# A two-layer graph attention kernel: one group in thirteen, instead of one in five, summed through a weighted adjacency

### Which function is being tuned?

```python
def _L0_gnn_ref(x, r_h, src, dst, W, Wr, Att, Loop):
    n = x.shape[0]
    h = x
    for l in range(W.shape[0]):          # 2 layers
        hh = h @ W[l]
        rh = r_h @ Wr[l]
        hs = hh[src]
        a = Att[l]
        d = hh.shape[1]
        e = hs @ a[:d] + (hh @ a[d:2 * d])[dst] + rh @ a[2 * d:]
        e = jnp.where(e > 0, e, NEG_SLOPE * e)
        alpha = _segment_softmax(e, dst, n)
        msg = alpha[:, None] * (hs + rh)
        agg = jax.ops.segment_sum(msg, dst, num_segments=n)
        h = jax.nn.relu(agg + hh @ Loop[l])
    return h

x = _layernorm(x + _L0_gnn_ref(x, edge_attr_128, src, dst, W, Wr, Att, Loop), axis=-1)
```

### What does the change do?

Of the 64 groups of a layer, 60 are gathered and 4 are dense (before, 52 and 12). A turn has 12 slots instead of 4; the ring of buffers keeps its four places and is gone round three times in a turn. The pieces of a dense group are laid out anew over the 12 slots: it is still scored in one turn, and it is built, multiplied and closed in the next, so the last dense group of a layer closes inside the last turn and no longer behind it. The cut diff, with TensorE's part:

```diff
+SLOTS = 12
 def split(groups):
-    turns = (groups + RING + 1) // (RING + 1)
-    return turns, groups - RING * turns
+    turns = (groups + 1) // (SLOTS + 1)
+    dense = groups - SLOTS * turns
+    assert dense == turns - 1
+    return turns, dense
...
+        def slots_of(turn):
+
+            return [(step, step % RING, SLOTS // RING * turn + step // RING) for step in range(SLOTS)]
+
+
+        DROP_AT, ALPHA_AT, ADD_AT, WINDOW_AT, PICKS_AT, HOTS_AT, SCORE_AT = 0, 1, 4, 5, 6, 7, 8
+        WEIGH_AT = {1: (0, 5), 2: (5, 10), 3: (10, K)}
         Z_PARTS = ((0, 7), (7, K))
-        BUILDS = {0: {"rows": (0, 1), "summed": (2, 3), "end": (4,)},
-                  1: {"features": (5, 6), "rows": (7, 8), "summed": (9, 10), "end": (11, 12)}}
-        SUMMED = {2: {"features": (0, 8), "rows": (8, 12), "summed": (12, 20), "end": (20, 26)},
-                  3: {"features": (26, 32), "rows": (32, 36), "summed": (36, 44), "end": (44, BLOCKS)}}
+        BUILDS = {1: {"rows": (0,), "turned": (1, 2)}, 2: {"rows": (3,), "turned": (4, 5)},
+                  3: {"rows": (6,), "turned": (7, 8)}, 4: {"rows": (9,), "turned": (10,)},
+                  5: {"rows": (11,), "turned": (12,)}}
+        SUMMED = {6: {"rows": (0, 6), "turned": (6, 16)}, 7: {"rows": (16, 22), "turned": (22, 32)},
+                  8: {"rows": (32, 38), "turned": (38, BLOCKS)}}
+        PARTS_AT, MEANS_AT, RESULT_AT = 9, 10, 11
...
                             ins.then_inc(summed_up, 1)
-                            fill("summed")
                             if has_after:
                                 back_to_columns(after, n + 1)
...
+                            fill("turned")
                             if has_window:
-                                turn_window(l, window_turn, window_slot, n + 2, has_before)
+                                turn_window(l, window_round, window_slot, n + 2, has_before)
                             if has_after:
                                 peak_rise(after, n + 1, False)
...
                     turns(pe, body)
-                    m = (l + 1) * GD
-                    T.matmul(ps_cols_d[:, 3:4], last_to_first[:], peak_prev[:], start=True, stop=True).then_inc(last_peak_ready, 1)
                     turn_means((l + 1) * GS, (l + 1) * GS)
-                    turn_parts(m)
                     next_features(l, RING - 1, (l + 1) * GS)
-                    place_parts(m, False)
-                    pe.wait_ge(joined_made, l + 1)
-                    pe.wait_ge(held_sums_made, l + 1)
-                    T.matmul(ps_sum_d[:, 0:S_COLS], joined[:], held_sums[:], start=False, stop=True).then_inc(summed_up_d, 1)
-                    turn_dense_means(m)
-                    dense_features(l, m, window_t_held, m)
```

More of the change, by code:

```diff
@@ L68, in gnn_program @@
     GS = G - GD
+    ROUNDS = GS // RING
     FULL_TILES = E // P
@@ L476, in uses @@
         def uses(l, turn):
-            return l * TURNS + turn + 1
+            return l * ROUNDS + turn + 1
         TILE_STEPS = ("dst_float", "rider", "part", "raw", "score", "spread_score", "spread_dst", "lay_out", "other_pen",
@@ L525, in turns @@
             body(1, "second")
-            body(2, "third")
-            with eng.Fori(3, TURNS - 1) as turn:
+            with eng.Fori(2, TURNS - 1) as turn:
                 body(turn, "middle")
@@ L616, in body @@
                     def body(turn, kind):
-                        for slot in range(RING):
-                            if kind == "first" and l == 0:
+                        for step, slot, r in slots_of(turn):
+                            if kind == "first" and l == 0 and step < RING:
                                 continue
-                            n = l * GS + RING * turn + slot + 1
+                            n = l * GS + RING * r + slot + 1
                             pool.wait_ge(summed_up, n - RING)
-                            pool.wait_ge(idx_loaded[slot], 16 * uses(l, turn))
+                            pool.wait_ge(idx_loaded[slot], 16 * uses(l, r))
                             pool.sem_inc(passed, 1)
@@ L822, in body @@
                     def body(turn, kind):
-                        for slot in range(RING):
-                            i = RING * turn + slot
+                        ours, built = turn, turn - 1
+                        of_ours, of_built = l * GD + turn + 1, l * GD + turn
+                        for step, slot, r in slots_of(turn):
+                            i = RING * r + slot
                             n = l * GS + i + 1
-                            d, m = turn - 1, l * GD + turn
-                            if kind != "first":
+                            if not (kind == "first" and step < RING):
                                 sp.wait_ge(summed_up, n - RING)
@@ L830, in body @@
                                 load_edges(GD + i, slot)
[L831 to L836, removed]
                                 load_masks(GD + i, slot)
-                                if slot == 3:
-                                    load_alpha(d, m)
                             elif l == 0:
                                 load_masks(GD + i, slot)
-                            load_window(l, i, slot, n)
[L843 to L851, removed]
+                            if step == 0 and building(kind):
+                                store_alpha(built, of_built)
+                            if step == 1 and building(kind):
+                                load_alpha(built, of_built)
+                            if step == 4 and scoring(kind):
+                                load_dense_rows(l, ours, of_ours)
+                            if step == 10 and scoring(kind):
+                                load_dense_edges(ours, of_ours)
+                            load_window(l, i, slot, n)
+                            if step == 11 and building(kind) and l == L - 1:
+                                load_residual(built)
+                            if step == 4 and kind in ("middle", "last"):
+                                store_dense(l, turn - 2, of_built - 1)
+                            if kind == "first" and step == RING - 1:
+                                if l == 0:
+                                    store_features()
+                                else:
+                                    load_table_again()
                     turns(sp, body)
@@ L1355, in body @@
                         first, last = kind == "first", kind == "last"
[L1356 to L1362, removed]
+                        ours, built = turn, turn - 1
+                        of_ours, of_built = l * GD + turn + 1, l * GD + turn
+                        for step, slot, r in slots_of(turn):
+                            n = l * GS + RING * r + slot + 1
+                            has_before = not (first and step == 0)
+                            has_after = not (last and step == SLOTS - 1)
+                            before = step_on(slot, r, -1)
                             late = has_before and l == L - 1
-                            builds = BUILDS.get(slot, {}) if building(kind) else {}
+                            builds = BUILDS.get(step, {}) if building(kind) else {}
                             def after_part():
                                 carried_drop(n, slot % 2)
-                                if slot == 0 and building(kind):
+                                if step == ALPHA_AT and building(kind):
                                     take_alpha(of_built)
                                 cell_factors(built, of_built, builds.get("rows", ()))
-                                if slot == 2 and closing(kind):
-                                    dense_result(l, closed, of_closed, n - 2)
+                                if step == RESULT_AT and building(kind):
+                                    dense_result(l, built, of_built, n - 2)
                             def after_fused():
-                                if slot == 3 and scoring(kind):
+                                if step == SCORE_AT and scoring(kind):
                                     dense_parts(l, ours, of_ours, n + 1)
@@ L1392, in body @@
                                 inverse_total(n - 1, 1 - slot % 2)
-                            if slot == 0 and building(kind):
+                            if step == DROP_AT and building(kind):
                                 dense_drop(of_built)
[L1395 to L1399, removed]
@@ L1400, in body @@
-                            if slot == 2 and scoring(kind):
+                            if step == PARTS_AT and building(kind):
+                                places(built, of_built)
+                                if last:
+                                    join(l)
+                            if step == MEANS_AT and building(kind):
+                                dense_inverse(of_built)
+                            if step == PICKS_AT and scoring(kind):
```

(146 more changed lines are left out.)

110 lines of the change are left out of this document (41 added, 69 removed).

### What did one profiled run look like?

How to read it: one execution, slowest core, us unless ns; L and a number is a source line. 1 busy time by engine, 2 the same in 40 slices (tenths; PEclk the granted TensorE clock), 3 DMA queues, 4 the chain that set the end, 5 groups by cost and what they waited for, 6 DMA issues and landing times.

```text
span 2710.6 us, 48667 instructions
## 1 busy us (share of the span) xinstructions
PE 2218.5 (82%) x11539; PEld 1708.7 (63%) x11539; DVE 1690.2 (62%) x8757; ACT 1026.4 (38%) x3349; POOL 1311.2 (48%) x1374
## 2 busy tenths in 40 slices
PE   1788888888888888888946987978978878878878
PEld 1557666666666666667734756756757657656667
DVE  7666656656656656666446666656666666666654
ACT  0243442443443443433422443533433433533524
POOL 7455455455454454454167554444444545545440
PEclk9788998988988989989978988989988988989989
DMA  8433333333333333333254433433333423424420
GB/s 199 103 96 92 103 81 92 101 81 92 99 84 91 95 89 91 89 95 89 53 138 113 111 83 93 108 80 92 97 91 82 109 75 96 111 64 109 107 65 11
DMA packets 348188, 253.99 MB, mean 94 GB/s; under 512 B 48591, under 2 KB 323149, under 8 KB 347981
## 3 DMA queue, kind: packets, MB, share of 16 engines
q1 hardware_dynamic: 304717, 162.65, 22.3%
q0 software_dynamic: 43264, 89.36, 14.7%
HBM read 239.92 MB, written 11.96 MB: 93 GB/s over the span
## 4 chain that ended last, share of the span: by engine, by line
PE 61%; DVE 20%; issue 8%; DMA 3%; ACT 3%; POOL 2%; SPq 1%; DVEq 1%; ACTq 0%; POOLq 0%
PE ps_sum L1651 17%; PE spare L1746 8%; PE spare L1721 8%; PE spare L1724 7%; DVE product L1225 4%; DVE planes L1053 3%; DVE product L1089 3%; PE spare L1734 3%; PE spare L1674 3%; DMA alpha_table<-alpha_d 2%; PE ps_chain L1634 2%; POOL planes L598 2%; DVE hot_edges L1210 2%; PE ps_sum L1660 2%; PE ps_chain L1627 1%
## 5 line engine op out<-in xcount | busy, mean ns | idle before, releaser
L598 POOL DMA_INDIRECT planes<-hidden,src_idx x676 | 649.7, 961 | 692.4 <-issue 365.4
L598 POOL DMA_INDIRECT planes<-features,src_idx x624 | 605.1, 970 | 618.7 <-issue 369.3
L1651 PE MATMUL ps_sum<-planes 128*128 128x260 f32 x2704 | 754.2, 420 | 32.6 <-ACT planes L1970 30.3
L1651 PEld LDWEIGHTS ps_sum<-planes 128*128 128x128 f32 x2704 | 529.4, 209 | 165.4 <-ACT planes L1970 71.3
L1089 DVE CUSTOM_DVE_ANT_0 product<-planes,ps_vec 128x256 f32<-128x256 f32 x1352 | 477.3, 416 | 18.3 <-DVE planes L1053 9.0
L1970 ACT ACTIVATE planes<-planes,alpha 128x128 f32<-128x128 f32 x1352 | 430.6, 395 | 3.4
L1746 PE MATMUL spare<-cells,table 128*128 128x156 f32 x2352 | 378.9, 316 | 0.0
L1746 PEld LDWEIGHTS spare<-cells,table 128*128 128x128 f32 x2352 | 358.4, 207 | 4.9
L1133 DVE SCALAR_TENSOR_TENSOR peak_b<-head_pen,ps_chain,peak_a 128x13 f32<-128x13 f32 (+1 forms) x104 | 24.8, 238 | 521.3 <-PE ps_chain L1634 516.8
L1934 ACT ACTIVATE window_t<-ps_turns 128x128 f32<-128x128 f32 x104 | 28.6, 275 | 740.6 <-PE ps_turns L1592 740.6
L1721 PE MATMUL spare<-keyed,aimed 128*128 128x300 f32 x624 | 249.5, 485 | 67.5 <-DVE keyed L1285 53.4
(11 more groups left out here) (312 smaller groups left out, 2918.2 us busy)
## 6 DMA issues: line engine op xcount, KB each, us to landing
planes<-edge_attr SPq DMA_DIRECT2D x104, 832.0 KB, 5.8
src_row<-row_table SPq DMA_DIRECT2D x24, 832.0 KB
hot_edges<-edge_attr SPq DMA_DIRECT2D x24, 832.0 KB
planes<-hidden,src_idx POOLq DMA_INDIRECT x676
planes<-features,src_idx POOLq DMA_INDIRECT x624
hidden<-result SPq DMA_DIRECT2D x52, 64.5 KB, 1.7
window<-x SPq DMA_DIRECT2D x52, 64.0 KB, 2.0
window<-hidden SPq DMA_DIRECT2D x52, 64.0 KB, 1.9
```

The source lines that it names most:

```text
L598: nc.gpsimd.indirect_dma_start(planes[:, X_OF[slot], t, 0:width], None, what[0:N, :], bass.IndirectOffsetOnAxis(ap=src_idx[:, slot, t:t + ...
L1651: ins = T.matmul(ps_sum[b][:, 0:S_COLS], planes[:, HOT_OF[slot], t, 0:D], added_of(slot, t), start=t == 0, stop=alone and t == K - 1)
```

### How fast was the old version?

| what | value |
| --- | --- |
| time, median of 3 runs | 2708.35 us |
| the profiled execution: its own time / its span | 2712.4 us / 2710.6 us |
| mean granted TensorE clock (share of full speed) | 0.893 |
| busy share: PE / PEld / DVE / ACT / POOL | 82% / 63% / 62% / 38% / 48% |
| chain that ended last, by engine | PE 61%; DVE 20%; issue 8%; DMA 3%; ACT 3% |
| first matmul of a gathered group starts at | 71.9 us |
| longest wait of POOL, at the change of layers | 72.5 us |
| gathered groups / dense groups, both layers | 104 / 24 |

### Did it help?

Change in run time: -20.3%.

The kernel after the change takes 2158.72 us (median of 4 runs, 2149.26 to 2169.39), the kernel before 2710.48 us beside it (4 runs). The ratio is 0.797, with a 95% interval of 0.793 to 0.801: 551.8 us are gone, where the forecast was 2430 us in a range of 2340 to 2560 us. The profiled execution of the kernel after has a span of 2167.6 us.

What follows compares the result with a forecast made beforehand. TensorE and its loop with VectorE were taken to bound the slots. 120 slots (2016 us), 8 dense groups (252 us) and start and change of layers (144 us) summed to 2412 us, raised to 2430 us, range 2340 to 2560 us.

Steps and rivals of the forecast that it cites:

- The direction: Whole kernel: faster by over 0.2% at 0.88, within 0.2% at 0.03, slower at 0.09.
- TensorE and its loop with VectorE: All slots: said to bound them, with TensorE busy for 82% of the span.
- the price of a gathered slot: A plain slot, without dense work: put at 16.8 us; 120 of them make 2016 us.
- 144 us for the ends: Start (71.9 us) and change of layers (72.5 us), said to stay at 144 us together.
- The 16.2 us under it: Gathered group's part of a 23.8 us slot, after taking off dense scores, rows and columns.
- The 0.6 us on top, for gaps: Plain slot: put at 16.8 us over the 16.2 us read, since neither loop would run without gaps.
- the 16.1 us that 13 gathers take on GpSimd: GpSimd in a slot: 0.94 us per gather and 0.30 us between, nearly the same as the 16.2 us.
- The price of a dense group: Dense group's addition to its turn: 98.7 - 67.2 = 31.5 us; 8 of them make 252 us.
- 18 us that were added for unevenness: Added to the 2412 us sum for uneven slots and gathers nearly without a pause, giving 2430 us.
- spreading would not make a dense group dearer: Dense group spread over 12 slots: should not add more than 31.5 us.
- The feared way to a slower kernel: TensorE waits in every slot and gets a lower clock: plain slots 20.5 us, 2764 us in all; slower had 0.09.

### Why the prediction missed the size of the gain

The main cause of the gain is the exchange of groups itself: a dense group costs some 44 to 46 us and a gathered one less than 14 us, and the change exchanges 16 of the one for 16 of the other. With the dense groups left out (and 7 of the 13 gathers of a group issued), the kernel before takes 1665 us and the kernel after 1795 us. So the 24 dense groups cost 1045 us, 43.5 us each, and the 8 remaining ones 364 us, 45.5 us each (42.6 with 7 of 13 gathers on both sides): 681 us less, while the rest of the kernel costs 130 us more. These two make up the gain of 551 us by construction. The 130 us are only 8 us for each of 16 gathered groups because the kernel before, without its dense groups, loses about 125 us in 18 turns of its loop, and the kernel after about 36 us in 4; both are estimates from their traces, against turns of the same kernel that are written out. With these taken off, a gathered group is 13.7 us and, against the kernels with every turn written out (2651 and 2128 us), a dense group is 46 us in either layout. Sixteen exchanges at these prices are 520 us, an estimate; the written-out kernels differ by 523 us, measured. The other 28 us of the gain are turns of the loop that are no longer taken. How thinly the dense pieces lie is a smaller part inside the sum: packing them into fewer slots again gave back 64 us.

Point by point:

- The direction held, and so did that dense groups cost more time than gathered ones. TensorE and its loop with VectorE were said to bind the slots: TensorE stays about as full (81%) after the change, and with 6 of 13 gathers left out the time moved by 1%, so that GpSimd did not bind the kernel as a whole.
- **The step that failed is the price of a gathered slot, put at 16.8 us.** It measured 13.8 us: 1795 us for 120 slots without dense work, less 144 us for the ends. Over 120 slots that is 365 us. The 16.2 us under it were read from a slot of 23.8 us that also scored a dense group, by taking off the dense instructions on the way, 7.6 us. The same slot of the kernel before with the dense groups left out takes 13.7 us, so they cost 10.1 us there. These are the start of the slot, the end of TensorE's wait for VectorE, the ten records of the edge sums and the end of the slot, in the kernel without dense groups:

```profile
916.35 0.23 DVE L1148 TENSOR_SCALAR total<-ps_sum 128x1 f32<-128x1 f32 x1
...
924.85 0.38 PE L1618 MATMUL ps_chain<-shift_down,run_fwd 128*1 128x128 f32 x2 [2.26 <-DVE run_bwd L1112]
...
925.61 2.46 PE L1642 MATMUL ps_sum<-planes 128*128 128x260 f32 x10
...
930.05 0.15 DVE L1148 TENSOR_SCALAR total<-ps_sum 128x1 f32<-128x1 f32 x1
```

  In the slot with dense work, which lasts from 1453.64 to 1477.48 us, the wait ended with this line, and the ten records, from 1470.49 us, took 4.18 us:

```profile
1466.57 0.58 PE L1627 MATMUL ps_chain<-shift_down,run_fwd 128*1 128x128 f32 x2 [6.78 <-DVE run_bwd L1114]
```

  Up to the end of the wait the dense slot is 4.4 us longer, for 4.7 us of dense scores on VectorE. Behind it, it is 5.7 us longer, for 2.9 us of dense matmuls on the way. So what the subtraction left with the wrong group, 2.5 us, lies behind the wait, where the clock had fallen. The windows of that slot show it (columns: window, its length, busy time of PE, PEld, DVE, ACT and POOL with counts, granted clock, DMA share, GB/s):

```profile
1453.00:1459.60 6.60, 3.89 (x21) 2.75 (x21) 6.53 (x37) 4.22 (x14) 4.94 (x6) 1.00 0.61 156
1466.60:1470.50 3.90, 3.63 (x16) 0.78 (x16) 1.77 (x9) 0.50 (x2) 2.99 (x4) 0.50 0.29 59
1470.50:1477.00 6.50, 6.50 (x28) 5.20 (x27) 1.90 (x9) 0.59 (x3) 4.92 (x6) 0.73 0.26 51
```

  Before the wait the granted clock is 1.00 (2.4 GHz), behind it 0.50 (1.2 GHz), then 0.73 as a mean of both levels. In a slot of layer two of the kernel after with its dense groups left out, where TensorE's wait at the same place is 2.2 us, it is 1.00 on both sides:

```profile
995.90:1002.00 6.10, 5.84 (x31) 4.25 (x31) 6.03 (x36) 5.22 (x18) 0.93 (x1) 1.00 0.58 154
1004.20:1009.50 5.30, 4.86 (x26) 3.50 (x26) 2.31 (x11) 0.99 (x4) 4.08 (x5) 1.00 0.23 51
```

  The ten records of the edge sums take 4.18 us in the first case and 2.46 us in the second: 1.7 of the 2.5 us. The Trainium skill, "TensorE: Matmul & The Clock Gate", section "What's actually happening", says that the throttled clock is the default state and that activity releases it. The trace agrees, with 0.50 behind a wait of 6.78 us and 1.00 where the wait is 2.2 us.
- The 0.6 us on top, for gaps, were not there, and the 16.1 us that 13 gathers take on GpSimd, which had been taken as support for the price, are no floor of a single slot: early slots of layer one run at 13.7 us with every gather in place. They bind a run of plain slots: at the start of layer two, five slots in a row take 16.7 us each with all gathers and 13.6 us with 7 of 13. So 13.8 us is the price in the loop of VectorE and TensorE. It can hold in the kernel after, as 120 groups at 16.1 us are 1932 us of its 2159 us, an estimate: the longer slots with dense work leave GpSimd time to catch up.
- The price of a dense group, put at 31.5 us, was 45.5 us. It was worked out as what four gathered slots left of a turn, so it took the opposite of the first error: too much for the gathered slots is too little for the dense group. What was left was also shared among 26 turns, though there are 24 dense groups; shared among 24 it is 34.1 us, and with 13.8 us for a gathered slot it would have been 47.1 us. Over 8 groups the 14 us are 112 us the other way. The sum closes: 365 - 112, and 18 us that were added for unevenness, make the 271 us between 2430 and 2159. Because the change makes gathered slots more and dense groups fewer, the same misreading made the exchange look half as good as it was: 31.5 - 16.8 = 14.7 us for each of 16 groups against 45.5 - 13.8 = 31.7 us.
- That spreading would not make a dense group dearer held: it made it 8 us cheaper than the packed layout. The feared way to a slower kernel, a lower clock in every slot, did not come: the mean granted clock is 0.892 after and 0.893 before.

What stays open: no kernel with all 13 gathers and no dense groups was run. Why the slots of a loop's turn behind its head are longer than written-out ones was not traced to an instruction; the kernel after, with every turn written out, gained 31 us over four turns of the loop, while VectorE's waits at their heads are only 5.4 us in its trace. Nor was it tried how much a dense group costs in the old four slots with every turn written out; the 46 us above are an estimate.

### What carries over to other kernels?

The price of a kind of work is read best from a stretch in which it runs alone; where a mixed stretch is all there is, taking the other kind's instructions off the chain leaves behind what they did to the rest, a clock that fell in their wait above all. When two kinds of work share a turn, an error in one price reappears in the other with the opposite sign, and a change of their ratio adds the two up: leave one kind out, in both kernels, and the exchange rate is measured, once what the loop itself costs has been taken out: here that was 3.3 us a turn with dense work and about 7 us without. A mean rate of a producer behind a ring of buffers is a floor for the mean slot, not for each slot; it shows where short slots follow one another.

### What did the runs show of the hardware?

Turning a loop was not free. Written out, the 18 loop turns of the kernel before gave back 59 us, 3.3 us each, and VectorE's 17 waits at the heads of turns (54.6 us in all, at most 4.1 us) were gone. One of these waits is the first line below; the second is what the DMA view of the 3.9 us up to its end (660.0 to 663.9 us) says of queue q14, which carries instructions (packets, MB, share of 16 engines).

```profile
663.94 0.16 DVE L1150 TENSOR_SCALAR total<-ps_sum 128x1 f32<-128x1 f32 x1 [3.90 <-issue]
...
q14 instruction: 2, 0.02, 2.0%
```

The 16 waits of 2.7 us and more all have such a packet in them, which starts 1.8 to 3.2 us before they end. The packets do not say for which engine they are. The Trainium skill, "Runtime: NRT & Kernel Launch", section "Instruction fetch mechanics", says that a taken branch to code that is no longer held stalls the engine while the code is fetched. The trace agrees: the packets lie inside the waits, and the waits go with the loop.
